# Eight chunks of Q in the pass over row tiles, and the third K job inside the attention

## The diff under test

V's two halves share the first half of `pB`. The freed bank takes one Q chunk (`row_chunk`) in each of the iterations 9 to 16: heads' pairs 4 to 7 of the "A" jobs, first those of tokens 0 to 511, then 512 to 1023. ScalarE evicts it with its bias. To have Wq ready, the weights are loaded and folded in the order Q, K instead of K, Q, and `Wb0` and `Wb1` are filled in that order. `PRE` falls from 16 to 12, so the four chunks of the K job of heads' pair 2 move into the attention, which now holds 44 chunks. The slots are laid out anew, with some slots for turns alone, and the scaling comes six slots after the turn instead of five.

```diff
-    PRE = END[JOBS.index(("K", 2))]
+    PRE = END[JOBS.index(("A", 1))]
     JPRE = 4
+    ROW0 = 9
+    ROWC = [CHUNKS.index((JOBS.index(("A", hp)), c)) for c in range(2)
+            for hp in range(4, HP)]
+    INS = [n for n in range(PRE, NCH) if n not in ROWC]
...
-    CHUNK_AT, SQ_AT, GATE_AT, TURN_AT = {}, {JPRE: 1}, {JPRE: 2}, {2: 0, 3: 0}
-    slot = 3
-    for n_ in range(PRE, NCH):
+    CHUNK_AT, SQ_AT, GATE_AT, TURN_AT = {}, {}, {}, {2: 0, 3: 0}
+    slot = 1
+    for n_ in INS:
         j_, c_ = CHUNKS[n_]
         CHUNK_AT[n_] = slot
         slot += 2
-        if c_ == 0 and j_ >= JPRE + 2:
-            SQ_AT[j_ - 1], GATE_AT[j_ - 1], TURN_AT[j_ - 2] = slot, slot + 1, slot + 1
+        if 10 <= j_ <= 2 * HP:
+            sums = j_ - 2 + c_ if c_ < 2 else 0
+        else:
+            sums = j_ - 1 if c_ == 0 and j_ > JPRE else 0
+        if sums:
+            SQ_AT[sums], GATE_AT[sums] = slot, slot + 1
+            if sums > JPRE and sums - 1 not in TURN_AT:
+                TURN_AT[sums - 1] = slot + 1
             slot += 2
+        if (j_ in (6, 8) and c_ == 1) or (j_ in (10, 12, 14) and c_ == 3):
+            TURN_AT[j_ - 1] = slot
+            slot += 1
...
-    SCALE_AT = {n_: TURN_AT[j_] + 5 + c_ + (4 if j_ == 3 else 0)
+    SCALE_AT = {n_: TURN_AT[j_] + 6 + c_ + (4 if j_ == 3 else 0)
...
         def v_proj(k, nn):
-            if k >= 1:
-                t.wait_ge(bv.ev, 2 * (k - 1) + nn + 1)
+            t.wait_ge(bv.ev, 2 * k + nn)
...
-                mm = t.matmul(pB[:, 512 * nn:512 * (nn + 1)],
+                mm = t.matmul(pB[:, 0:512],
...
+        def row_chunk(m, part):
+            hp, c = JOBS[CHUNKS[ROWC[m]][0]][1], CHUNKS[ROWC[m]][1]
+            if part[0] == 0:
+                t.wait_ge(wf.fold, 8)
+                t.wait_ge(lnC.ev, 4 * (c + 1))
+                if m >= 1:
+                    t.wait_ge(pr.re, m)
+            for dc in part:
+                mm = t.matmul(pB[:, 512:1024],
+                              Wb0[:, 1024 * dc + 128 * hp:1024 * dc + 128 * (hp + 1)],
+                              fmA[:, T * dc + 512 * c:T * dc + 512 * (c + 1)],
+                              start=(dc == 0), stop=(dc == DC - 1))
+            if part[-1] == DC - 1:
+                mm.then_inc(pr.rj, 1)
...
             if it >= 3:
                 v_proj(it - 3, 1)
+            if ROW0 <= it <= TC:
+                row_chunk(it - ROW0, range(0, 4))
             if 1 <= it <= TC:
                 ffn_tw(ffB, it - 1, pW)
+                if ROW0 <= it:
+                    row_chunk(it - ROW0, range(4, 8))
                 bias_cols(it - 1)
                 ffn_o(ffB, it - 1)
...
         chunk(11)
-        chunk(12)
         t.wait_ge(pr.cl, 3)
         t.wait_ge(pr.gr, 3)
         job_sq(3)
         job_gate(3)
-        for n in range(13, PRE):
-            chunk(n)
...
+            if it >= 3:
+                v_evict(it - 3, 0)
             if 1 <= it <= TC:
                 gate_sig(ffB, it - 1, pH)
-            if it >= 3:
-                v_evict(it - 3, 0)
...
             if it >= 3:
                 v_evict(it - 3, 1)
+            if ROW0 <= it <= TC:
+                m = it - ROW0
+                hp = JOBS[CHUNKS[ROWC[m]][0]][1]
+                s.wait_ge(wf.acc, DC)
+                s.wait_ge(pr.rj, m + 1)
+                s.activation(chunk_dst(ROWC[m]), pB[:, 512:1024], AF.Identity,
+                             bias=qkb[:, DC + hp:DC + hp + 1]).then_inc(pr.re, 1)
```

More of the change, by code:

```diff
@@ L323, in build_core @@
     bv = Sems(nc, "bv", "mm ev")
-    pr = Sems(nc, "prep", "pj sq ce sp ss sg cl gr rt tr te wr rk rq nm vs")
+    pr = Sems(nc, "prep", "rj re pj sq ce sp ss sg cl gr rt tr te wr rk rq nm vs")
     at = Sems(nc, "att", "al sg av g0 g1 ev")
@@ L487, in pool_prog @@
                 dc = it % DC
-                dst = Wb1 if it < DC else Wb0
+                dst = Wb0 if it < DC else Wb1
                 g.wait_ge((wf.ld0, wf.ld1)[it % 2], 16 * (it // 2 + 1))
@@ L533, in square @@
         def square(n):
-            g.wait_ge(pr.ce, n - PRE + 1)
+            if n in ROWC:
+                g.wait_ge(pr.re, len(ROWC))
+            else:
+                g.wait_ge(pr.ce, INS.index(n) + 1)
             g.wait_ge(pr.ss, CHUNKS[n - 8][0] + 1)
@@ L549, in pool_prog @@
         for p in range(P0):
-            for n in range(PRE, NCH):
+            for n in INS:
                 if CHUNK_AT[n] + 1 == p:
                     square(n)
+                    if n + 1 in ROWC:
+                        square(n + 1)
+                        square(n + 2)
                     if n + 1 == END[JOBS.index(("K", HP - 1))]:
-                        g.wait_ge(pr.pj, n + 1)
+                        g.wait_ge(pr.pj, PRE + INS.index(n) + 1)
                         wload(Wb1, "bWo", wl.bWo)
@@ L615, in load_w @@
             y.dma_start(out=half(wst, i),
-                        in_=AP(dram["bWk" if i < DC else "bWq"], 128 * 1024 * (i % DC),
+                        in_=AP(dram["bWq" if i < DC else "bWk"], 128 * 1024 * (i % DC),
                                [[1024, 128], [1, 1024]])
@@ L690, in sync_prog @@
             if p == CHUNK_AT[NCH - 1] + 2:
-                y.wait_ge(pr.pj, NCH)
+                y.wait_ge(pr.pj, PRE + len(INS))
                 y.dma_start(out=bo_all, in_=AP(dram["bbo"], 0, [[0, 128], [1, D]])
@@ L966, in chunk @@
                 if n == 0:
-                    t.wait_ge(wf.fold, 8)
+                    t.wait_ge(wf.fold, 16)
                     t.wait_ge(ao.ev, TC)
@@ L971, in chunk @@
                     t.wait_ge(lnC.ev, TC)
-                    t.wait_ge(wf.fold, 16)
+                    t.wait_ge(pr.re, len(ROWC))
                 elif n >= PRE:
@@ L1378, in vector_prog @@
                 i = it - 1
-                qv = qkb[:, DC * (i // DC):DC * (i // DC) + DC]
+                qv = qkb[:, DC:2 * DC] if i < DC else qkb[:, 0:DC]
                 v.wait_ge(wf.mm, i + 1)
@@ L1427, in kq_pair @@
         def kq_pair(p):
-            for n in range(PRE, NCH):
+            for n in INS:
                 if CHUNK_AT[n] + 1 == p:
-                    v.wait_ge(pr.pj, n + 1)
+                    v.wait_ge(pr.pj, PRE + INS.index(n) + 1)
                     v.tensor_scalar(chunk_dst(n), pF, chunk_bias(n), None, ALU.add
@@ L1638, in v_evict @@
             s.activation(act1[:, 1024 * k + 512 * nn:1024 * k + 512 * (nn + 1)],
-                         pB[:, 512 * nn:512 * (nn + 1)], AF.Copy,
+                         pB[:, 0:512], AF.Copy,
                          scale=cfac[:, k:k + 1]).then_inc(bv.ev, 1)
```

## What the kernel has to compute

```python
x = x + attn_a(layernorm(x))          # circular binding, linear in q
x = x + ffn(layernorm(x))             # 8 experts of rank 16, top 2
# attn_b, 16 heads of 64:
x_norm = layernorm(x) * ln_w + ln_b
q = l2norm(split_heads(x_norm @ Wq))
k = l2norm(split_heads(x_norm @ Wk))
v = split_heads(x @ Wv)
align = einsum('bhtd,bhsd->bhts', q, k)
resonance = sigmoid((align - 0.29514) * 15.0)
gate_q = einsum('bhtd,d->bht', q, gq)
gate_k = einsum('bhsd,d->bhs', k, gk)
modulation = resonance * gate_q[..., :, None] * gate_k[..., None, :]
collapse = einsum('bhts,bhsd->bhtd', modulation, v)
x = x + merge_heads(collapse) @ Wo + bo
x = x + ffn(layernorm(x))
```

## Baseline

| | before |
|---|---|
| Time, median of 3 runs | 979.04 us (978.27 to 990.0) |
| Profiled execution, its own time | 977.64 us |
| Its span, slowest core | 976.1 us |
| TensorE busy | 847.5 us (87%) |
| ScalarE busy | 661.1 us (68%) |
| VectorE busy | 397.3 us (41%) |
| GpSimd busy | 384.7 us (39%) |

### Profiler output for the unedited kernel

One profiled execution on the slowest core, in us unless ns is written; L12 is line 12 of the kernel. 1 busy time (PEld: TensorE's weight loads), 2 busy tenths in 40 slices (PEclk: granted clock), 3 DMA queues, 4 the chain that ended last, 5 costly groups with the idle time before them and its releaser, 6 DMA issues.

```text
span 976.1 us, 20015 instructions; the slowest of 8 cores (962.9 to 976.1 us)
## 1 busy us (share of the span) xinstructions
PE 847.5 (87%) x6382; PEld 363.0 (37%) x6382; DVE 397.3 (41%) x759; ACT 661.1 (68%) x736; POOL 384.7 (39%) x434
## 2 busy tenths in 40 slices
PE   4579995969989987879999999999989999999774
PEld 2345462424444443433333333333323333333232
DVE  5753110055556554033433243333334545545235
ACT  4641011224544544668999999999999999999932
POOL 3332200045555654385465646644432112212200
PEclk9999997988999999989999999999999999999987
DMA  6597506302544551044123215542241222132102
GB/s 218 156 166 90 22 33 184 75 23 65 132 148 142 163 172 45 2 109 100 46 57 89 74 48 98 124 115 67 73 132 34 82 93 98 66 107 84 72 22 87
DMA packets 40904, 90.59 MB, mean 93 GB/s; under 512 B 14563, under 2 KB 15331, under 8 KB 39782
## 3 DMA queue, kind: packets, MB, share of 16 engines
q1 hardware_dynamic: 24662, 77.75, 26.7%
q0 software_dynamic: 16144, 11.57, 8.8%
HBM read 82.63 MB, written 17.70 MB: 103 GB/s over the span
## 4 chain that ended last, share of the span: by engine, by line
PE 66%; issue 8%; DMA 7%; ACT 6%; DVE 6%; POOL 3%; DVEq 3%; SPq 1%; ACTq 0%; POOLq 0%
PE pP L724 14%; PE pP L1140 12%; PE pA L1124 4%; PE pP L1124 4%; PE pB L1124 4%; PE pA L929 4%; ACT xt L1681 3%; DMA xt<-x 3%; PE pP L864 3%; DVEq L1278 2%; PE pB L945 2%; PE pP L717 2%; PE pA L913 1%; PE pB L913 1%; PE pB L803 1%
## 5 line engine op out<-in xcount | busy, mean ns | idle before, releaser
L1681 ACT ACTIVATE xt<-pA 128x1024 bf16<-128x1024 f32 x171 | 180.8, 1057 | 9.3 <-PE pA L1124 8.5
L1681 ACT ACTIVATE xt<-pB 128x1024 bf16<-128x1024 f32 x171 | 180.6, 1056 | 6.8 <-PE pB L1124 6.2
L1681 ACT ACTIVATE xt<-pP 128x1024 bf16<-128x1024 f32 x170 | 179.5, 1056 | 6.4 <-PE pP L1124 5.7
L1140 PE MATMUL pP<-xt,act 128*64 128x512 bf16 x1024 | 161.3, 394 | 1.2 <-ACT xt L1681 1.2
L724 PE MATMUL pP<-fmA,Wb 128*64 128x512 bf16 x768 | 100.2, 381 | 7.6 <-issue 7.5
L502 POOL TENSOR_TENSOR rr<-rr,mhalf 128x16 f32<-128x16 f32 (+1 forms) x24 | 93.7, 3903 | 24.0 <-DVE graw L1409 15.2
L536 POOL TENSOR_TENSOR handle<-act 128x512 bf16<-128x512 bf16 x48 | 54.3, 1132 | 109.6 <-DVE act L1431 109.6
L1431 DVE TENSOR_SCALAR act<-pP,qkb 128x512 bf16<-128x512 f32 x48 | 36.0, 751 | 105.1 <-PE pP L724 105.1
L1124 PE MATMUL pB<-act,act 64*128 64x512 bf16 x342 | 66.5, 384 | 8.6 <-ACT xt L1681 5.6
L1140 PEld LDWEIGHTS pP<-xt,act 128*64 128x64 bf16 x1024 | 36.7, 108 | 96.8 <-issue 96.8
L1124 PE MATMUL pA<-act,act 64*128 64x512 bf16 x342 | 66.7, 385 | 6.8 <-ACT xt L1681 5.0
(11 more groups left out here) (201 smaller groups left out, 1274.6 us busy)
## 6 DMA issues: line engine op xcount, KB each, us to landing
xt<-x SPq DMA_DIRECT2D x32, 512.0 KB, 5.8
xb<-xt SPq DMA_DIRECT2D x16, 512.0 KB, 6.9
xt<-rn SPq DMA_DIRECT2D x16, 512.0 KB, 6.0
xt<-rn SPq DMA_DIRECT2D x32, 256.0 KB, 3.9
scf<-rn SPq DMA_DIRECT2D x64, 128.0 KB, 3.1
xt<-xb SPq DMA_DIRECT2D x12, 512.0 KB, 3.7
y<-xt SPq DMA_DIRECT2D x12, 512.0 KB, 2.7
act<-bWk SPq DMA_DIRECT2D x8, 512.0 KB, 4.8
```

What stands on the lines that cost most here:

```text
L1140: mm = t.matmul(pS[64 * a:64 * a + 64, :], act1[:, 1024 * sc + 128 * hp + 64 * a: 1024 * sc + 128 * hp + 64 * (a + 1)], RB[:, 1024 * (i % ...
L1681: s.activation(RB[:, 1024 * (i % 4):1024 * (i % 4) + 1024], score_ps(i)[:], AF.Sigmoid, bias=-THRESH * SHARP, scale=SHARP).then_inc(at.sg, 1)
```

## Measured

The kernel needs nearly the same time, 0.48% more.

The changed kernel took 981.88 us in the median against 976.99 us for the kernel before, measured again beside it; the ratio is 1.0048, with a 95% interval of 1.0033 to 1.0063. It is slower by 4.9 us in the medians and by 4.7 us by the ratio, which leaves out the executions of a slower state with one die at a lower clock. The profiled execution has a span of 978.2 us on its slowest core.

What follows compares the result with a forecast made beforehand. TensorE was taken to set the pace in the pass over row tiles. The terms, 7.4 + 1.8 - 2.4 = +6.8 us, gave 986 us, 8 times in 10 between 978 and 992.

Steps and rivals of the forecast that it cites:

- V's single bank: End of the pass over row tiles: two evictions now part V's last 24 matmuls, some 2 x 0.9 us, +1.8 us.
- the attention's gain: Attention: eight chunks leave and four enter; 16 sigmoids at some 0.15 us each make it 2.4 us shorter.
- The chunks in the pass: Last eight iterations over row tiles: eight Q chunks add 13.8 us of TensorE, 7.4 us after what is hidden.
- The hidden part: Same iterations: a chunk's second half fills only the 0.55 us wait for the transposed gate, 4.4 us over eight.
- The 2 us that I granted besides for row loads and lost clock: Same iterations: denser work hides part of row-load waits and a little lost clock, 2 us, an estimate.
- The K chunks in front: Ahead of the attention: removing four chunks, 6.9 us of TensorE in a transfer's shadow, brings nothing.
- The rival that I named: Attention: new Q and K order, scaling one slot later, removes more stalls, say 8 us, giving 978 us; no separate chance.

## Looking back

### Why the prediction was right in sum, and wrong in two of its terms

The forecast was slower by 6.8 us, 986 us; measured were 981.88 against 976.99 us, 4.7 us slower by the ratio. Direction and range held, but in part by luck: two terms of opposite sign were too small, V's single bank by 2.0 us and the attention's gain by 4.8 us. And 2 us of the distance between 986 and 981.88 is that the forecast started from 979.04 us for the kernel before, which measured 976.99 beside the changed one.

**Main cause.** The change spends 8.0 us on eight Q chunks in the pass over row tiles and 3.8 us at its end on V's single bank, and gets 7.2 us back in the attention. It would have got about 14 us, but the four K chunks (128 columns by 512 tokens each) that it brings into the attention cost 6.8 us there and save nothing in front. With those four chunks left in front, the kernel took 1.0007 times the time before (0.9988 to 1.0026); with V's last two tiles in two banks as well, 0.9959 (0.9941 to 0.9978).

**The chunks in the pass: right, with two errors that nearly cancel.** I forecast 7.4 us, from 1.73 us of TensorE a chunk less what waits can hide; it was 8.0 us. The hidden part was read a little short: I took the 0.55 us of idle time, but the stretch that a half chunk can fill runs from the transposition of the gate to the bias columns, 0.77 us. So 0.7 us of each chunk is hidden, 5.7 us in all. The 2 us that I granted besides for row loads and lost clock rested on no row, and did not come. With the chunk in one piece instead of two, an iteration took 12.7 us instead of 11.9 and the kernel 1.0121 times the time before (1.0090 to 1.0153): the split is all that hides anything.

**V in one bank: right mechanism, half the size.** I forecast two waits for evictions, 1.8 us; it was 3.8 us. The idle times, 1.04 and 1.14 us, are near the forecast of 0.9; runs of matmuls that no longer overlap add some 0.16 us each (1.89 less 1.73), and three cores at full clock took 17.8 us against 15.2 before. The rest is the clock, which my sum left out here: on the other five cores it fell to half in the first of the three V halves, ahead of these pauses already, and the end took 19.2 to 20.5 us. With two banks for the last two row tiles it took 15.4 us on every core, so the clock's share comes with the single bank too; by what step, no run shows. The Trainium skill, "PSUM — Partial Sum Buffer", section "Summary: rules for kernel authors", advises a different bank for reading PSUM while a matmul runs. No run here lets a matmul write into the bank that is being read; what the trace adds is the price of having only one bank, 1.04 and 1.14 us of idle TensorE.

**The K chunks in front: right in the number, not in the reason.** I said that the four chunks' 6.9 us of TensorE lie in the shadow of a transfer that the first scores wait for, and bring nothing. From V's last eviction to the first sigmoid it was 30.8 us before, 30.8 us after, and 30.7 us with the chunks put back. But the first scores wait for two things: VectorE's scaling of Q and K behind that transfer, and ScalarE's eviction of the last chunk in front. The eviction was the later one on six of eight cores before, and on all eight with the four chunks put back. So on most cores the chunks were not in the transfer's shadow. Without them the scaling, which ends 29.4 to 30.5 us behind V's last eviction, takes the place of an eviction that had ended 29.9 to 30.1 us behind it. That the two nearly tie I hadn't seen.

**The attention: the term that failed.** I priced four chunks fewer at 2.4 us, by the rate of sigmoids in two windows, and it was 7.2 us. That rate hardly changed where chunks run: ScalarE finished 41 instructions in 40 us against 40. What it doesn't price are the pairs of score tiles that take longer than the usual 1.8 to 2.0 us. Some are single stalls. Before, VectorE waited 4.37 us for the transfer in front of a late scaling, the eviction of the output projection's first sums stood behind it, and one pair took 4.59 us; in the new slots that stall is gone, and pairs 140 to 152 take 23.0 us instead of 26.0. The new slots make another, which costs 1.9 us more in pairs 60 to 70. The other 6.1 us are many short waits: ahead of pair 140 and apart from pairs 60 to 70, 25 pairs took some 2.4 us before, where ScalarE waits about 0.45 us for scores behind half a chunk, and 15 do after. Netting eight chunks out and four in also hid that both sides are large: with the Q chunks out alone, and the slots laid out anew, the attention was 14.0 us shorter (505.5 to 491.5; no run separates chunks and slots), and the four K chunks put 6.8 us back. By the timed ratios the K chunks cost 4.0 to 6.0 us. Half of the 6.8 us is the stall near pair 64: Q's columns for two heads are scaled so late that the scores of pair 64 wait for them. Scaled one slot sooner, with all chunks where the change puts them, the attention was 494.8 us instead of 498.3 and the kernel 1.0011 times the time before (0.9987 to 1.0035). What is left, 3.3 us for four chunks, is 0.8 us each, not far from the 0.6 us that the windows gave; but 1.4 us of it lies again at one pair, 97 (3.19 us against 1.83), so it is no clean price.

**The rival that I named.** The strongest way to end not slower was that the new order, with one slot more between turn and scaling, removes more stalls than the chunks' worth. Stalls did go, but the profile doesn't put that down to the slot: with five slots instead of six everywhere the attention was 498.0 us, the same, with the stall near pair 64 gone and another, 5.70 us, at pair 97. Where the stalls fall depends on the whole table of slots. That kernel's timed ratio, 1.0074 (1.0052 to 1.0096), is above the changed one's, 1.0048, though; its profiled execution was its fastest, and by the mean core of all executions it is only 0.8 us slower (976.3 against 975.5 us). So the slot's own worth is open.

### What to carry to other kernels

Before work is moved out of a stage, look at every chain that its end waits for, and on every core: here two chains ended within 0.7 us of each other, so shortening one gained nothing, and the four chunks cost 6.8 us in the stage that took them. Price a move both ways, what leaves and what enters, and beside the mean rate of a loop count its longer iterations: one late scaling at the head of VectorE's queue cost 2.7 us (a pair of 4.59 us where 1.9 is usual), more than the 1.73 us that a whole chunk takes on TensorE. A buffer freed for other work costs little in the middle of a pipeline and shows at its end, where nothing lies between the uses.

### What the hardware showed

The same instructions in the same order ended the pass in 17.8 us on three cores and in up to 20.5 us on others. On core 1 TensorE had paused for 1.89 us before the last row's transposition. In the V half behind it, from the fourth matmul on, its clock was at half, and so it was through the next half, which began after another pause of 1.03 us (stretch, its length, busy us and instructions of PE, PEld, DVE, ACT and POOL, granted clock, DMA share, GB/s):

```profile
395.00:400.00 5.00, 3.11 (x20) 1.42 (x19) 0.00 (x0) 2.84 (x3) 1.34 (x4) 0.96 0.00 0
400.00:405.00 5.00, 3.96 (x10) 1.20 (x9) 0.00 (x0) 0.69 (x1) 0.00 (x0) 0.50 0.00 0
```

The eight matmuls of the next half took 3.57 us there and 1.89 us on core 0, which had pauses as long and stayed at a granted clock of 1.00. The Trainium skill, "TensorE: Matmul & The Clock Gate", section "What's actually happening", gives TensorE two clocks, 1.2 and 2.4 GHz; the trace agrees, with a granted clock of 0.50 in this stretch. So five cores paid more than the pauses' length and three didn't; which do, the traces don't explain. On all five the first V half was slow already, so the pauses for the evictions can't have started it. With V's last tiles in two banks the pause of 1.89 us stayed and the later ones went, and the end of the pass took 15.4 us on all eight cores, in both kernels that were made so. How one bank brings the half clock isn't shown.
